# A twelve-layer decoder on one core: GpSimd stages expert weights two tiles further ahead, in a ring of five

## The diff under test

GpSimd copies tiles 0, 1 and 2 ahead of its first round, and in each later round j copies tile j+2 ahead of the send of tile j-2, where it copied tile j. The ring WR gets five slots for all three mixtures, so a copy of tile t waits for the down product of tile t-5. ScalarE and VectorE copy in the same rounds as before.

```diff
-    LD, WB, ST, HELD = 8, 4, 4, 8
+    LD, WB, ST, HELD, AHEAD = 8, 5, 4, 8, 2
...
                 for j in range(NT + 2):
-                    if "pool" in copies and j < NT:
-                        if j % HELD == 0:
-                            es = held(nc.gpsimd, EJI, j, NE - 1)
-                        stage(j, es[j % HELD])
+                    for t in range(0 if j == 0 else j + AHEAD, min(j + AHEAD + 1, NT)):
+                        if "pool" in copies:
+                            if t % HELD == 0:
+                                es = held(nc.gpsimd, EJI, t, NE - 1)
+                            stage(t, es[t % HELD])
                     if j >= 2:
                         send(j - 2)
```

## The program it belongs to

```python
# L0: swiglu, 8 experts, two chosen per token
h = _swiglu(t @ w1 + b1); y = h @ w2 + b2; acc = acc + we[:, None] * y
# L2: gelu, 8 experts, two chosen per token
h = jax.nn.gelu(xf @ W1[e] + b1[e], approximate=False)
out = out + (h @ W2[e] + b2[e]) * cw[:, e:e + 1]
# L3: gated, 8 experts, the nearest one per token
a, g = jnp.split(xn @ up_w[e], 2, axis=-1)
out = jnp.where((ids == e)[..., None], (a * jax.nn.silu(g)) @ down_w[e], out)
```

## Where the time went without the edit

| what | value |
|---|---|
| median of three runs | 3765.01 us |
| profiled execution, its own time and its span | 3759.32 us, 3757.5 us |
| PE, DVE, ACT, POOL busy over the span | 77%, 65%, 52%, 41% |
| swiglu mixture, window 1200 to 1250 us: PE, DVE, ACT, POOL busy | 35.95, 34.83, 30.86, 29.12 us |
| instructions of POOL there (a copy and a send a tile) | 42 |
| gelu mixture, window 3200 to 3250 us: PE, DVE, ACT, POOL busy | 38.70, 20.43, 21.85, 32.65 us |
| granted TensorE clock in both windows | 1.00 |
| tile loops, first up product to last send | about 1121 to 1288 us, and 3115 to 3298 us |

### Its profile

The page is one execution under the profiler, slowest core; times in us unless marked ns, Lnnn a source line. Parts: engine busy times, 40 slices in busy tenths (PEclk is TensorE's granted clock), DMA queues, the critical chain, the costliest instruction groups (busy, mean ns, idle before and its releaser), DMA issues. The chain is left out here.

```text
span 3757.5 us, 77507 instructions
## 1 busy us (share of the span) xinstructions
PE 2884.3 (77%) x28667; PEld 2038.6 (54%) x28667; DVE 2456.8 (65%) x7148; ACT 1969.0 (52%) x3803; POOL 1538.9 (41%) x1205
## 2 busy tenths in 40 slices
PE   2899999888747568988999999956645656757956
PEld 1677777556536455666455555534433346745646
DVE  6788888756547667967565655549982543457965
ACT  2677777634426545655554545444423723455747
POOL 3545545322166514500455454523221256624544
PEclk9999999999859888999999999977767859988968
DMA  4333333221112201000000000000006011110003
GB/s 134 53 56 54 55 55 58 44 82 47 47 53 60 83 4 60 2 1 1 2 2 2 2 2 2 2 1 18 18 26 207 12 47 54 52 50 35 2 23 102
DMA packets 103265, 150.91 MB, mean 40 GB/s; under 512 B 26266, under 2 KB 76524, under 8 KB 101756
## 3 DMA queue, kind: packets, MB, share of 16 engines
q1 hardware_dynamic: 91546, 123.11, 13.1%
q0 software_dynamic: 10912, 22.70, 1.7%
q10 hardware_dynamic: 434, 0.15, 0.0%
HBM read 81.13 MB, written 49.04 MB: 35 GB/s over the span
## 5 line engine op out<-in xcount | busy, mean ns | idle before, releaser
L1496 PE MATMUL banks<-XC,WR 128*128 128x128 f32 x1448 | 204.0, 285 | 83.0 <-DVE XC L1916 30.7
L1727 POOL DMA_INDIRECT expert_results<-Y,DST x181 | 176.7, 977 | 173.5 <-DVE DST L1909 79.9
L458 DVE TENSOR_REDUCE MX<-banks 128x8 f32<-128x1152 f32 x128 | 173.0, 1352 | 102.1 <-PE banks L275 102.0
L1496 PEld LDWEIGHTS banks<-XC,WR 128*128 128x128 f32 x1448 | 180.3, 196 | 102.0 <-ACT XC L1616 37.8
L2449 POOL TENSOR_TENSOR SM<-SM,RZ 128x1232 f32<-128x1232 f32 x64 | 143.8, 2247 | 197.4 <-DVE RZ L2491 196.2
L1714 POOL DMA_INDIRECT sorted_rows<-SRC,IDX x160 | 156.7, 979 | 127.4 <-DVE IDX L1842 80.8
L427 POOL TENSOR_TENSOR KT<-KT,FL 128x512 f32<-128x512 f32 x64 | 81.6, 1276 | 302.1 <-DVE FL L447 302.1
L384 ACT COPY PT<-banks 128x384 f32<-128x384 f32 x384 | 170.1, 477 | 48.1 <-PE banks L285 44.3
L285 PE MATMUL banks<-sb_c_ident,SM 128*128 128x128 f32 x1152 | 183.0, 286 | 9.8 <-ACT PT L384 9.4
L2433 ACT COPY PT<-banks 77x512 f32<-77x512 f32 x256 | 142.9, 582 | 88.8 <-PE banks L2352 85.9
L2778 POOL TENSOR_TENSOR KQ<-T,EX 128x1024 f32<-128x1024 f32 x32 | 75.3, 2352 | 253.9 <-ACT EX L2759 253.9
(11 more groups left out here) (571 smaller groups left out, 8680.1 us busy)
## 6 DMA issues: line engine op xcount, KB each, us to landing
FL<-RAW SPq DMA_DIRECT2D x512, 64.0 KB, 2.3
sorted_rows<-in_zeros_dram SPq DMA_DIRECT2D x33, 528.0 KB, 8.1
XR<-sorted_rows SPq DMA_DIRECT2D x181, 66.0 KB, 1.8
SRC<-expert_results SPq DMA_DIRECT2D x16, 512.0 KB, 7.8
T<-s4d_k_dram SPq DMA_DIRECT2D x8, 1024.0 KB, 10.4
weight_region<-in_l_ffn__wall_dram SPq DMA_DIRECT2D x1, 4112.0 KB
film_dram<-F SPq DMA_DIRECT2D x8, 512.0 KB, 2.9
FO<-film_dram SPq DMA_DIRECT2D x8, 512.0 KB, 4.1
```

Of the source, the lines that this page charges most:

```text
L458: nc.vector.tensor_reduce(MX[:, n % 2], sc, AXX, ALU.max).then_inc(s.mx, 1)
L1496: ins = nc.tensor.matmul(up_bank(j, c // 2)[:, (c % 2) * P:(c % 2 + 1) * P], w[:, at * P:(at + 1) * P], XC[:, j % 2, :], start=True, stop= ...
L1727: nc.gpsimd.indirect_dma_start(out=results, out_offset=bass.IndirectOffsetOnAxis(ap=DST[:, j % ST:j % ST + 1], axis=0), in_=Y[:, j % ST, : ...
```

## Measured

New time over old: 0.9755, so faster.

The changed kernel takes 3674.01 us (median of six runs, 3666.80 to 3675.36) where the kernel before, run beside it, takes 3764.91 us: ratio 0.9755, 95% interval 0.9743 to 0.9768.

The account below looks back on a forecast made before the run. Once the GpSimd wait is gone, a busy engine was taken to bound each tile: 3765 us less 66 (34 gelu, 32 swiglu) gives 3699, plus 4 for starting and draining makes 3703 us, within 3678 to 3735.

Parts of the forecast that it names:

- The mechanism: Gelu and swiglu mixtures: GpSimd copies tile j+1 only after sending tile j-2, so up products wait; the change removes this wait.
- the prediction's rival: Up products truly wait for the column copy; copies ahead crowd VectorE, delay sends 0.1 us a tile: 3775 us; slower 0.02.
- the pace after the change: A busy engine bounds each tile: gelu mixture from 2.58 to 2.1 us, swiglu mixture from 2.33 to 1.88 us.
- the two additions: Allowances above engine limits: gelu mixture 1.90 raised to 2.1 us a tile, swiglu mixture 1.66 to 1.88 us.
- the terms: Savings over 71 tiles in each mixture: gelu 0.48 us a tile, 34 us; swiglu 0.45 us a tile, 32 us.
- starting and draining: 4 us left for these, added to the 3699 us sum.
- the gated mixture: The third mixture, without a GpSimd copy: the longer ring gives it at most 1 us.
- The longer ring: Ring of five for the weight copies: each copy waits for a down product that the sends have already passed.

## Review

### Why the direction was right and the size wrong

**The mechanism held: GpSimd's program order was the gate, and this is the main cause.** GpSimd took the copy of the next tile's weights only after it had sent an earlier tile's results. That closed a loop from an up product through the down product right behind it, its eviction and its send to the copy and the up product two tiles on: 5.21 us for two tiles in the gelu mixture and 4.61 in the swiglu one. With the copy ahead, the idle time before the up products falls from 83.0 to 0.3 us over the whole kernel, and the two loops from 163.8 us (swiglu) and 182.4 (gelu) to 119.4 and 135.5, together 91.3 us less; the kernel takes 90.9 us less by the medians. The order alone is shown to do it, in both directions: with the copy put behind the send instead, no work added, the kernel took 4249.58 us where the kernel before took 3761.74; with the copies one tile ahead and the old ring of four it took 3673.89 us.

**The idle time was put down to the right engine.** The profile had named a column copy (the eviction of turned rows) as what ended most of these waits. The prediction took it, by the order of the program, for the column copy of the tile behind, and read the gate as GpSimd's copy of weights. In the turn that it read, that copy ended at 3204.45, 0.11 us before the up product. The column copies still take 0.28 us at the same place in VectorE's round, and the wait is gone. So the prediction's rival falls, in which the column copy was the true wait and the kernel got slower.

**The step that failed is the pace after the change.** The prediction found the limits of the engines and then added to them: 1.90 us became 2.1 in the gelu mixture, because GpSimd (1.88 us) was near its limit too and copies of GpSimd and VectorE stretch each other; about 1.66 us became 1.88 in the swiglu mixture, for a chain of activations "not ideal". The size of neither addition was worked out from a row, and little of them came, 0.04 of 0.20 us and 0.05 of 0.22. Over the two loops a tile takes 1.94 us in the gelu mixture and 1.71 in the swiglu one. In the gelu mixture the up products follow each other at 1.89 us once the loop has started, TensorE is busy 110.00 of 110 us, and the GpSimd copies take 725 ns, not longer than the 728 before. In the swiglu mixture undisturbed up products are 1.59 or 1.60 us apart (1198.92, 1200.52), but with the longer turns between them 59 tiles go in 100 us, 1.69 each. So the limits themselves, 1.90 and 1.66 us, were near: the same sum without the two additions gives 71 x 0.68 + 71 x 0.67 = 96 us, where the two loops lost 91.3. With them the terms were 34 and 32 us, and measured 46.9 and 44.4. That is 25 us of the 29 us missed. The other 4 us are what was set aside for starting and draining, which lie almost wholly inside the loops as measured; the gated mixture's 2.9 us the other way nearly cancels against the 2.3 us by which the medians fell more than the profiled spans.

**A check by the length of the loop was not made.** Two tiles further ahead, the loops span four tiles: 5.21 / 4 = 1.30 and 4.61 / 4 = 1.15 us a tile, far under the 1.89 and 1.59 us that the engines need in an undisturbed turn. So nothing of the loop was left to add. Even over three tiles it gives 1.74 and 1.54 us, still below, and the kernel with one tile ahead has loops of 135.8 and 118.4 us, like the changed one.

**The longer ring was not needed.** The prediction wanted five slots so that a copy waits only for a down product that is long done. Five slots with the old order gave a ratio of 0.9991 (0.9980 to 1.0001), and copies two tiles ahead with four slots gave 0.9746 (0.9730 to 0.9762), like the change itself (0.9755): the copies waited 7.3 us for down products in the gelu mixture, off the path. The Trainium skill (Perfetto Trace Analysis, Optimization Strategy) says that the same gap repeating on the engine that should be saturated can mean too few buffers. Read so, the gap that came in every second tile here would have closed with the fifth slot. It did not; the measurement decides, and the cause was the order of one engine's program.

**The gated mixture got 2.9 us longer, where at most 1 us shorter was expected.** It has no GpSimd copy, and the ring is not shown to cause it: the kernels that copy ahead with four slots took 58.8 (one tile ahead) and 59.9 us (two) there, the one with five slots alone 59.1, the kernel before 57.2, each in one profile. What differs is how long VectorE waits for result transfers to land before it computes destinations: 20.8 us in the changed kernel and 16.6 in the kernel before, and 18.3, 18.8 and 19.6 us in those three. One such wait of 2.19 us ends at 3601.99 and holds VectorE's gate product (the activation times the other half of the up product) and the down product behind it. Why these waits differ is left open.

### What to carry to other kernels

An engine that both sends old results and prepares new inputs closes a loop through its program order, even when every buffer is free. Write the loop down with its start-to-start times, divide by the tiles that it spans, and compare with the busiest engine: one tile further ahead was enough here, as the quotient (1.74 and 1.54 us) was below that engine's pace. Then the pace comes out near the busiest engine's own, here 1.94 us for a limit of 1.90 and 1.71 for 1.66, and an allowance needs a row behind its size. Before a ring is made longer, see in the program whether a slot is in the loop at all.

### What the runs showed of the hardware

- A send that had to wait starts late in the record: the eviction in the gelu mixture ended at 3201.76 and the send starts at 3202.60, 0.84 us later; in the swiglu mixture an eviction ended at 1199.78 and the send starts at 1200.62, again 0.84. A send that is ready while GpSimd copies starts 0.17 us after the copy in the gelu mixture, 0.17 to 0.22 in the swiglu one. The closed loop has the 0.84 us in it; the prediction, which added up GpSimd's work, had only the 0.17. The Trainium skill (Perfetto Trace Analysis, DMA Instruction — SWDGE (GPSIMD)) puts the end of such a record at the last descriptor written, and not where the data has been moved. The trace agrees: the record of a send takes 0.98 us, and its data lands 2.2 us after the start of the record in the median.
- A wait can cost TensorE twice. With GpSimd's copy put behind its send, TensorE stood idle for about 2.7 us before each up product. Its granted clock was then 0.60 in a stretch of 50 us where it had been 1.00, the median matmul took 421 ns instead of 275, and the kernel lost 488 us where 320 were expected from the loop at full clock.
